# A four-stage convolution network: rounded steps in one in-place ring of 7, half taps, image 0's im2col in two parts, and a place of its own for the last image's x3

## The chip, the cores and the metric

The kernel runs on one core of a Trainium2 chip. The metric is device time in microseconds, from the first to the last instruction of one execution; 2% of it is about 24 us.

## What is computed

Four images of 64 channels, 56 x 56, go through four layers (B = 4):

```python
# L0: 3x3 convolution with sign weights, K = 576 in 36 parts of 16; each partial sum is rounded and clipped
psum = jnp.einsum('blnt,ntc->blnc', A.reshape(B, OH * OW, N, T), X.reshape(N, T, OUT_CHN))
psum_q = _round_ste(jnp.clip(psum / 2.0 ** SHIFT, qn, qp))          # -16 .. 15
acc = psum_q.sum(axis=2).transpose(0, 2, 1)
x = _oa(acc, 8) * 2.0 ** SHIFT * scale                               # wraps to 8 bits
# L1: self-attention over the 3136 pixels (q, k of 8 channels, v of 64), gamma * out + x
# L2: depthwise 3x3 + BN + relu; channels with a small maximum are cut to 0;
#     pointwise 64x64 + BN + relu, cut again
# L3: router on the pooled image picks 2 of 8 experts; each: 3x3 conv to 128, BN, silu, 1x1 conv to 64, BN;
#     shared 1x1 conv + silu; shared + weighted experts + x
```

## The kernel before, in words

Every queue's program is written out in the order in which it is issued; semaphores join the engines. The program is a line of stages: `image_round(-1)`, then for each image b `attention(b)` and `image_round(b)`, then a tail. An image round interleaves three images: layer L0 with q, k and v of image b+1, layer L2 of image b, and the experts (L3) of image e = b-1. So round 0 has no experts, round 3 no L0, and the tail has the experts of image 3 alone. Each round is counted in 80 blocks (`BLOCKS`), one for each fifth of one of the 16 expert convolutions; per block every engine's program says what of the other images stands there (`PLANS`, `QK_AT`, `V_AT`).

L0 of one image is 72 steps (4 chunks of 7 rows of each image half, 18 pairs of K parts each). A *main step* on TensorE (`main_step`) makes one pair's products in a pair of PSUM banks of `work`; ScalarE rounds them to int16 (`round_step`, `rounded`), VectorE clips them to bf16 (`clip`, `clipped`), and TensorE adds them up in bank 0 of `acc` (`sum_step`). At the end of a chunk VectorE wraps and scales (`l0_result`), and TensorE makes q, k (`qk_step`) and v (`values`) of it. The split of q and k into bf16 parts goes ScalarE (`first_part`), VectorE (`qk_left`), ScalarE (`second_part`), GpSimd (`qk_parts`); attention starts when GpSimd has the last k. Main products, q, k, v, pointwise and shared products take turns in the two bank pairs of `work` (`RINGS`, `slot`), and TensorE waits for what was there two turns ago (`slot_free`). `rounded` and `clipped` are two rings of 4; a sum stands three blocks behind its main step (`LAG`).

The main steps read `tiles`, loaded by SP from an im2col copy in DRAM, three steps a load, five loads deep. The im2col of image 0 is made chunk by chunk (`first_split_rows` on VectorE, `first_im2col` on SP), that of a later image at once (`split` on GpSimd, `im2col`). The depthwise taps are nine VectorE instructions over the whole of `dw_y` (`tap`), then `y_relu` on ScalarE. `copy_x3` copies an image's x3 into the two padded places `x3_h` and `x3_v` that the experts' convolutions read; it waits for the convolutions of the image before, since the place is the same.

## Time and profile before

| | us |
|---|---|
| median of 3 runs (1213.36 to 1229.3) | 1220.1 |
| profiled execution | 1222.66 |
| its span, first to last instruction | 1220.9 |
| TensorE, ScalarE, VectorE busy | 1025.9, 823.3, 799.1 |
| mean granted TensorE clock | 0.907 of full |

The profile is of one execution. Busy shares are means over stages that have different limits, so the stages are to be read one by one; an engine that is idle costs something only where others wait for it.

### The profile page before, as it was taken

How to read it: one execution, taken by the hardware profiler on the slowest of the kernel's cores; microseconds unless marked ns; L12 is line 12 of the kernel's file. 1: busy time of each engine (PE TensorE's matmuls, PEld its weight loads, DVE VectorE, ACT ScalarE, POOL GpSimd, SP SyncE). 2: the span in 40 equal slices, each digit the busy share in tenths (PEclk: the TensorE clock that was granted, in tenths of full speed). 3: DMA queues.
4: the chain of work that ended last, by engine and by line, in shares of the span. 5: the costliest groups of instructions: out<-in, count | busy, mean ns of one | idle time of the engine just before them, and what ended most of it. 6: DMA issues, size and time to landing. Idle time of an engine off the chain costs nothing.

```text
span 1220.9 us, 20665 instructions
## 1 busy us (share of the span) xinstructions
PE 1025.9 (84%) x7112; PEld 446.4 (37%) x7112; DVE 799.1 (65%) x1946; ACT 823.3 (67%) x1971; POOL 197.9 (16%) x277
## 2 busy tenths in 40 slices
PE   0665769997776689999898899999888999999498
PEld 0442323333333323334444333344444333344143
DVE  6547449998655389987554599967454899863001
ACT  0444669996665589996566699986666899833111
POOL 0004112225001112223110122210011222200000
PEclk9977769999676779999899899999999799999799
DMA  8993690000434970003231295013330500000500
GB/s 234 231 246 102 241 306 2 1 2 17 113 88 112 327 221 2 1 2 93 76 87 53 58 333 180 2 29 97 100 84 8 117 1 2 1 9 14 116 7 20
DMA packets 94470, 113.98 MB, mean 93 GB/s; under 512 B 8270, under 2 KB 80414, under 8 KB 94366
## 3 DMA queue, kind: packets, MB, share of 16 engines
q1 hardware_dynamic: 91984, 109.79, 33.2%
q10 hardware_dynamic: 2382, 2.88, 0.8%
q8 instruction: 56, 0.92, 0.3%
q14 instruction: 48, 0.39, 0.1%
HBM read 51.10 MB, written 48.11 MB: 81 GB/s over the span
## 4 chain that ended last, share of the span: by engine, by line
PE 28%; ACT 21%; issue 9%; DVE 4%; SPq 1%; DMA 1%; POOL 0%; DVEq 0%; ACTq 0%; POOLq 0%
ACT probs L645 17%; PE acc L947 15%; PE work L790 3%; PE acc L864 2%; PE acc L802 2%; PE acc L963 2%; PE work L823 2%; PE work L853 1%; ACT factor L650 1%; DVE probs L1219 1%; ACT rounded L621 1%; ACT probs L629 1%; DVE clipped L1169 1%; SPq L471 1%; DMA x_hv<-x 1%
## 5 line engine op out<-in xcount | busy, mean ns | idle before, releaser
L645 ACT ACTIVATE probs<-work,neg_max 128x448 f32<-128x448 f32 (+1 forms) x700 | 434.8, 650 | 14.2 <-DVE neg_max L1185 14.2
L1185 DVE TENSOR_REDUCE neg_max<-work 128x1 f32<-128x448 f32 (+1 forms) x700 | 393.4, 615 | 14.3 <-PE work L853 14.3
L864 PE MATMUL acc<-probs,clipped 128*64 128x448 f32 (+3 forms) x1600 | 335.9, 501 | 2.3 <-POOL clipped L589 2.2
L621 ACT ACTIVATE rounded<-work 128x784 int16<-128x784 f32 x288 | 232.7, 819 | 154.7 <-PE work L790 151.8
L853 PE MATMUL work<-k,q 96*64 96x448 bf16 x1372 | 252.1, 387 | 23.0 <-POOL k L575 10.4
L947 PE MATMUL acc<-x_hv,chosen 128*64 128x392 f32 x1280 | 247.8, 502 | 2.3 <-DMA x_hv<-x 2.3
L1169 DVE TENSOR_SCALAR clipped<-rounded 128x784 bf16<-128x784 int16 x288 | 133.7, 475 | 174.0 <-ACT rounded L621 172.2
L790 PE MATMUL work<-tiles,w_lhs 96*64 96x392 bf16 x1152 | 178.2, 389 | 73.5 <-DVE probs L1219 26.6
L853 PEld LDWEIGHTS work<-k,q 96*64 96x64 bf16 x1372 | 78.6, 110 | 290.3 <-ACT probs L645 270.5
L589 POOL TENSOR_TENSOR clipped<-v_bias,v_factor 128x256 f32<-128x256 f32 (+1 forms) x200 | 108.0, 561 | 363.2 <-DVE v_factor L1202 334.2
L645 ACT ACTIVATION_READ_ACCUMULATOR probs<-work,neg_max 128x1 f32 (+1 forms) x700 | 155.1, 222 | 0.0
L802 PE MATMUL acc<-clipped,sel 128*64 128x392 bf16 x576 | 114.8, 386 | 40.1 <-DVE clipped L1169 22.3
L864 PEld LDWEIGHTS acc<-probs,clipped 128*64 128x64 f32 (+1 forms) x1600 | 117.4, 139 | 33.0 <-issue 8.3
L790 PEld LDWEIGHTS work<-tiles,w_lhs 96*64 96x64 bf16 x1152 | 74.4, 125 | 149.4 <-issue 47.2
L947 PEld LDWEIGHTS acc<-x_hv,chosen 128*64 128x64 f32 x1280 | 94.2, 139 | 79.0 <-issue 64.6
L684 ACT ACTIVATE probs<-acc,chosen 128x392 f32<-128x392 f32 x64 | 43.1, 674 | 92.0 <-PE acc L947 92.0
L575 POOL TENSOR_TENSOR q<-probs 96x784 bf16<-96x784 f32 x16 | 26.7, 1671 | 328.1 <-ACT probs L637 328.0
L1219 DVE SCALAR_TENSOR_TENSOR probs<-work,qk_bias,probs 96x784 f32<-96x784 f32 x32 | 33.0, 1030 | 69.6 <-ACT probs L629 69.5
L802 PEld LDWEIGHTS acc<-clipped,sel 128*64 128x64 bf16 x576 | 39.5, 124 | 94.4 <-DVE clipped L1169 61.5
L1348 DVE SCALAR_TENSOR_TENSOR shared<-acc,b_gated,shared 128x392 f32<-128x392 f32 x16 | 9.9, 619 | 92.0 <-PE acc L963 92.0
L823 PE MATMUL work<-x_pad,wqk 128*64 128x392 f32 x256 | 62.1, 610 | 4.4 <-DVE x_pad L1180 3.0
L629 ACT ACTIVATE probs<-work,qk_bias_m,part_mask 96x784 bf16<-96x784 f32 x32 | 32.0, 1001 | 47.2 <-PE work L823 47.2
(177 smaller groups left out, 633.8 us busy)
## 6 DMA issues: line engine op xcount, KB each, us to landing
tiles<-im2col SPq DMA_DIRECT2D x288, 152.2 KB, 2.7
im2col<-parts SPq DMA_DIRECT2D x27, 1218.0 KB, 17.5
x_hv<-x SPq DMA_DIRECT2D x32, 406.0 KB, 7.7
im2col<-parts SPq DMA_DIRECT2D x36, 304.5 KB, 8.7
out<-shared SPq DMA_DIRECT2D x32, 98.0 KB, 2.2
xf<-in_x SPq DMA_DIRECT2D x6, 406.0 KB, 16.4
x_hv<-in_L_conv_w ACTq DMA_DIRECT2D x1, 2304.0 KB, 11.5
xf<-in_x SPq DMA_DIRECT2D x4, 98.0 KB, 3.0
```

Source lines behind the costliest of these rows:

```text
L589: pool.tensor_tensor(v_scaled[0:rows, odd, lo:hi], vt, f, ALU.mult).then_inc(v_ready, 1)
L621: act.activation(rounded[:, n % RING], work[:, at:at + 2, 0:CH], ACT.Copy).then_inc(round_done, 1)
L645: act.activation(probs[0:rows, odd, u], work[0:rows, energy_bank(t % TURN, u), 0:KEYS], ACT.Exp, bias=neg_max[0:rows, odd, u:u + 1], accum ...
L790: mm = pe.matmul(work[C * half:C * half + C, at + h, 0:CH], w0_lhs[:, g, half, :], img[:, h, :, 0:W], start=True, stop=True)
L802: mm = pe.matmul(acc[C * h:C * h + C, L0_BANK, 0:CH], sel[:], clipped[:, n % RING, h], start=(g == 0), stop=(g == NPAIR - 1))
L823: mm = pe.matmul(work[C * half:C * half + C, at + h, 0:CH], lhs[:, C * half:C * half + C], x1[:, s, :], start=True, stop=True)
L853: mm = pe.matmul(work[r:r + C, energy_bank(t % TURN, u), 0:KEYS], queries[:, t * P + r:t * P + r + C], rhs, start=True, stop=True)
L864: mm = pe.matmul(acc[C * h:C * h + C, s, 0:n], v_scaled[0:rows, odd, u, :], probs[0:rows, odd, u, at:at + n], start=(t == 0), stop=(t == N ...
L947: mm = pe.matmul(acc[C * half:C * half + C, CONV_BANK + i % 2, 0:CH], chosen[:, e % 2, ex, to:to + C], taps(src, slice(0, P), at, c + NSUB ...
L1169: dve.tensor_scalar(clipped[:, j % RING], rounded[:, j % RING], QMIN, QMAX, ALU.max, ALU.min)\
L1185: dve.tensor_reduce(neg_max[0:rows, t % 2, u:u + 1], work[0:rows, energy_bank(t % TURN, u), 0:KEYS], AX.X, ALU.max, negate=True).then_inc( ...
L1219: dve.scalar_tensor_tensor(out=rest[:, i % 2], in0=work[0:QROWS, at:at + 2, 0:CH], scalar=qk_bias[:, w:w + 1], in1=h1[:, i % 2], op0=ALU.a ...
```

## The change

- `rounded` and `clipped` become one ring of 7 that is clipped in place; ScalarE now waits for the sum that last read the slot, VectorE for no sum. A sum stands 5 or 6 blocks behind its main step (3 or 4 for the last steps).
- Main steps are spread over 64 blocks of a round by `step_block`; some blocks have two.
- In round 0 the ring of bank pairs has a third place, banks 1 and 2 of `acc` (`DEPTH`), which only the experts' convolutions use in later rounds.
- The im2col of image 0 is made in two parts of 17 and 13 rows; SP's copies of the second part stand between tile loads. The load of w1 is issued at block 6 and its transposes stand at blocks 28 to 42, not 8 to 22.
- Each tap is two instructions of half the rows; `y_relu`, the maxima behind it and the weighing of the experts are spread over blocks.
- The experts' input of image 3 has its own place, `front`, which shares its bytes with `tiles` (done by then); `copy_x3(3)` stands in SP's queue before the last two stores of round 3, and its edges are zeroed in that round.

The core of the diff:

```diff
-LAG = 3
-RING = 4
+RING = 7
...
+def step_block(b, j):
+    if b < 0:
+        return j * 64 // STEPS
+    return (j - 2) * 64 // (STEPS - 2) if j >= 2 else -1
+
+def sum_block(b, j):
+    late = 6 if j % NPAIR == 0 else 5 if j < STEPS - 4 else 4 if j < STEPS - 2 else 3
+    return max([max(step_block(b, j), 0) + late] + ([sum_block(b, j - 1)] if j % NPAIR else []))
...
+DEPTH = {b: 3 if b == 0 else 2 for b in RINGS}
...
-        tiles = sb("tiles", [LROWS, SLOTS, GROUP, 2, SUB], BF16)
+        front = sb("front", [P, 2, PADDED])
+        tiles = front[0:LROWS].rearrange("p a n -> p (a n)").bitcast(BF16)[:, 0:SLOTS * GROUP * 2 * SUB].rearrange(
...
-        clipped = sb("clipped", [P, RING, 2, CH], BF16)
+        clipped = rounded[:].bitcast(BF16)
...
-        x3_h, x3_v = x3_hv[:, 0], x3_hv[:, 1]
+        x3_h, x3_v = [x3_hv[:, 0], front[:, 0]], [x3_hv[:, 1], front[:, 1]]
...
+        def ring_banks(b, kind, i):
+
+            k = RINGS[b].index((kind, i)) % DEPTH[b]
+            return (work[:, 2 * k:2 * k + 2] if k < 2 else acc[:, CONV_BANK:CONV_BANK + 2])[:, :, 0:CH]
...
             def copy_x3(e):
 
                 sp.wait_ge(z_done, e * 2 + 2)
-                if e == 0:
-                    sp.wait_ge(pads_zeroed, 2)
-                else:
+                sp.wait_ge(pads_zeroed, 4 if e == B - 1 else 2)
+                if 0 < e < B - 1:
                     sp.wait_ge(conv_mm, e * NCONV)
...
-                if n >= RING:
-                    act.wait_ge(clip_done, n + 1 - RING)
+                if m >= RING:
+                    act.wait_ge(sum_mm, n + 1 - RING)
...
-            def y_relu(b):
-                act.wait_ge(tap_done, b * KK + KK)
+            def y_relu(b, i):
+                act.wait_ge(tap_done, b * 2 * KK + 2 * KK - 1 + i)
...
             def clip(b, m):
                 j = STEPS * (b + 1) + m
                 dve.wait_ge(round_done, j + 1)
-                if j >= RING:
-                    dve.wait_ge(sum_mm, j + 1 - RING)
...
-            def tap(b, k):
+            def tap(b, k, i):
...
-                    dve.scalar_tensor_tensor(out=dw_y[:], in0=src, scalar=w, in1=dw_y[:],
+                    dve.wait_ge(tap_done, (b * KK + k) * 2 + i - 1)
+                    dve.scalar_tensor_tensor(out=dw_y[:, r0:r0 + n], in0=src, scalar=w, in1=dw_y[:, r0:r0 + n],
```

What this moves is seen best in the engines' own orders. SP's queue at the start, before: `first_im2col` of chunk 0, five tile loads of three DMAs, the im2col of chunks 1 and 2, five loads, chunk 3, the input of image 1, and the rest of the tiles.

```order
L429 DMA im2col<-parts 128x3x406 x9
L451 DMA tiles<-im2col 96x2x406 x15
L429 DMA im2col<-parts 128x3x406 x18
L451 DMA tiles<-im2col 96x2x406 x15
L429 DMA im2col<-parts 128x3x406 x9
L421 DMA xf<-in_x 64x1624
L422 DMA xf<-in_x 64x1624
L451 DMA tiles<-im2col 96x2x406 x42
```

And after (`tiles` has the name of the place it lies in, `front`):

```order
L458 DMA im2col<-parts 128x3x812 x9
L481 DMA front<-im2col 96x2x406 x15
L458 DMA im2col<-parts 128x3x812 x2
L481 DMA front<-im2col 96x2x406 x3
L458 DMA im2col<-parts 128x3x812
L481 DMA front<-im2col 96x2x406 x3
...
L450 DMA xf<-in_x 64x1624
L451 DMA xf<-in_x 64x1624
L481 DMA front<-im2col 96x2x406 x36
```

Nine copies of two chunks stand ahead of the first tile load, and the other nine lie singly between loads. The same queue at the end, from the copies for image 2 on, before:

```order
L471 DMA x_hv<-x 64x1624 x8
L457 DMA x_pad<-x_pad 64x58
L458 DMA x_pad<-x_pad 64x58
L478 DMA out<-shared 64x392 x8
L471 DMA x_hv<-x 64x1624 x8
L478 DMA out<-shared 64x392 x8
```

After:

```order
L501 DMA x_hv<-x 64x1624 x8
L487 DMA x_pad<-x_pad 64x58
L488 DMA x_pad<-x_pad 64x58
L508 DMA out<-shared 64x392 x4
L501 DMA front<-x 64x1624 x8
L508 DMA out<-shared 64x392 x12
```

The eight copies for image 3 went ahead of half of image 2's stores. TensorE's order at the head of round 0, from the last value products of attention 0 on, before (L790 main, L802 sums):

```order
L864 MATMUL acc<-probs,clipped 64x224 x2
L790 MATMUL work<-tiles,w_lhs 64x392 x8
L802 MATMUL acc<-clipped,sel 64x392 x4
L790 MATMUL work<-tiles,w_lhs 64x392 x4
L802 MATMUL acc<-clipped,sel 64x392 x2
```

After (L818 main, L830 sums; `acc` as a main step's output is the third bank pair):

```order
L884 MATMUL acc<-probs,rounded 64x224 x2
L818 MATMUL acc<-front,w_lhs 64x392 x4
L818 MATMUL work<-front,w_lhs 64x392 x8
L818 MATMUL acc<-front,w_lhs 64x392 x4
L818 MATMUL work<-front,w_lhs 64x392 x8
L818 MATMUL acc<-front,w_lhs 64x392 x4
L830 MATMUL acc<-rounded,sel 64x392 x10
L818 MATMUL work<-front,w_lhs 64x392 x4
```

Seven main steps stand ahead of the first sum where two stood.

## Rows read from the trace of the kernel before

**Rows 1.** Stage, its us, busy PE PEld DVE ACT POOL, clock, DMA share, GB/s

```profile
31.50:161.60 130.10, 87.59 (x704) 50.71 (x704) 66.20 (x187) 68.67 (x85) 21.28 (x11) 0.78 0.85 218
...
295.90:431.00 135.10, 89.51 (x616) 41.38 (x616) 75.39 (x143) 75.19 (x94) 22.35 (x12) 0.72 0.54 159
551.20:692.80 141.60, 123.56 (x985) 63.32 (x984) 79.10 (x150) 89.88 (x115) 22.42 (x12) 0.95 0.25 68
813.40:948.50 135.10, 118.69 (x984) 61.16 (x986) 73.72 (x150) 90.87 (x116) 13.39 (x8) 0.99 0.27 72
1069.10:1135.20 66.10, 65.28 (x394) 27.76 (x392) 30.20 (x48) 20.93 (x29) 0.00 (x0) 1.00 0.04 10
```

**Rows 2.** The same view, two stretches of 10 us in image 0

```profile
30.00:40.00 10.00, 6.75 (x36) 3.18 (x36) 5.98 (x50) 3.90 (x5) 0.00 (x0) 1.00 1.13 274
...
140.00:150.00 10.00, 6.88 (x64) 3.41 (x62) 4.18 (x8) 5.97 (x8) 1.67 (x1) 0.84 1.03 398
```

**Rows 3.** Timeline of SP's queue at the start: start us, us, what

```profile
8.36 7.69 SPq L429 DMA_DIRECT2D im2col<-parts  x9
22.22 9.86 SPq L451 DMA_DIRECT2D tiles<-im2col  x15
```

**Rows 4.** Timeline of PE in image 0; in brackets idle time before, and what ended it

```profile
31.54 1.52 PE L790 MATMUL work<-tiles,w_lhs 96*64 96x392 bf16 x8 [13.28 <-DMA tiles<-im2col]
...
66.86 0.87 PE L790 MATMUL work<-tiles,w_lhs 96*64 96x392 bf16 x4 [12.62 <-DMA tiles<-im2col]
...
99.94 0.54 PE L802 MATMUL acc<-clipped,sel 128*64 128x392 bf16 x2 [6.54 <-DVE clipped L1169]
...
109.23 0.53 PE L790 MATMUL work<-tiles,w_lhs 96*64 96x392 bf16 x4
```

**Rows 5.** Waits in round 0, 295.9 to 431: us in total, times, longest us

```profile
ACT rounded L621 <- PE work L790: 37.0, 40, 4.5
...
ACT probs L629 <- PE work L823: 14.4, 8, 5.3
...
PE acc L802 <- DVE clipped L1169: 9.3, 10, 2.1
...
PE work L790 <- DVE probs L1219: 6.2, 5, 1.5
...
PE acc L802 <- DVE probs L1176: 4.8, 3, 3.3
PE work L790 <- DVE v_bias L1229: 4.8, 3, 2.2
```

**Rows 6.** Timeline of DVE at the head of round 0

```profile
297.72 5.95 DVE L1169 TENSOR_SCALAR clipped<-rounded 128x784 bf16<-128x784 int16 x3
...
305.87 0.35 DVE L1169 TENSOR_SCALAR clipped<-rounded 128x784 bf16<-128x784 int16 x1
```

**Rows 7.** Timeline of PE at the end of round 0: the first energy product

```profile
430.98 1.33 PE L853 MATMUL work<-k,q 96*64 96x448 bf16 x6 [4.88 <-POOL k L575]
```

**Rows 8.** Timeline of PE in round 2

```profile
859.99 0.87 PE L790 MATMUL work<-tiles,w_lhs 96*64 96x392 bf16 x4 [3.27 <-DVE probs L1219]
```

**Rows 9.** Timeline of PE and SP: shared product of round 3, then that of the tail

```profile
1069.07 2.86 PE L932 MATMUL work<-x_hv,sh_cut 128*64 128x392 f32 x16
...
1137.72 10.28 SPq L471 DMA_DIRECT2D x_hv<-x  x8
...
1147.84 5.50 PE L932 MATMUL work<-x_hv,sh_cut 128*64 128x392 f32 x16 [12.69 <-DMA x_hv<-x]
1155.60 3.21 PE L947 MATMUL acc<-x_hv,chosen 128*64 128x392 f32 x12 [2.26 <-DMA x_hv<-x]
```

**Rows 10.** Groups of instructions: busy us, mean ns of one, idle before

```profile
L621 ACT ACTIVATE rounded<-work 128x784 int16<-128x784 f32 x288 | 232.7, 819 | 154.7 <-PE work L790 151.8 <-DVE clipped L1169 2.2
...
L1258 DVE SCALAR_TENSOR_TENSOR dw_y<-x_pad,dw_w,dw_y 128x1568 f32<-128x1568 f32 x32 | 59.1, 1846 | 0.3
...
L766 PE MATMUL acc<-ident,x_hv 128*64 128x128 f32 x128 | 11.7, 323 | 0.0
```

More of the change, by code:

```diff
@@ L553, in split @@
                 if n == 1:
-                    for s in range(NSUB):
+                    for s in range(2):
                         pool.wait_ge(im_first[s], 16 * KK)
@@ L671, in shared_silu @@
             def shared_silu(b, e, i):
-                at = slot(b, "shared", i)
                 if i == 0 and e > 0:
@@ L696, in image_round @@
                 for m in range(BLOCKS):
-                    if ahead and m < STEPS and (b < 0 or m >= 2):
-                        round_step(b, m)
+                    for j in MAINS[b][m] if ahead else ():
+                        round_step(b, j)
                     if e >= 0 and m % NBLK == 0 and m > 0:
@@ L789, in main_step @@
                     for half in range(2):
[L790 removed]
+                        mm = pe.matmul(out[C * half:C * half + C, h], w0_lhs[:, g, half, :],
                                        img[:, h, :, 0:W], start=True, stop=True)
@@ L829, in values @@
                 pe.wait_ge(x1_done, NSUB * (b + 1) + s + 1)
-                slot_free(b, "v", s)
-                bank, k = slot(b, "v", s), 0
+                ring_free(b, "v", s)
+                out, k = v_bank(b, s), 0
                 for lo, hi in V_TILES[s]:
@@ L975, in image_round @@
                     if ahead:
-                        sums(b, m)
-                        if m < STEPS and (b < 0 or m >= 2):
-                            main_step(b, m)
+                        for j in SUMS[b][m]:
+                            sum_step(b, j)
+                        for j in MAINS[b][m]:
+                            main_step(b, j)
                     if e >= 0:
@@ L1356, in image_round @@
                 ahead, e = b < B - 1, b - 1
+                if b >= 0 and ahead:
+                    clip(b, 0)
+                    clip(b, 1)
                 for m in range(BLOCKS):
-                    if ahead and m > QK0 - 3 and (m - (QK0 - 2)) % NPAIR == 0:
-                        l0_result(b, (m - (QK0 - 2)) // NPAIR)
-                    if ahead and m < STEPS:
-                        clip(b, m)
+                    if ahead and m in X1_AT[b]:
+                        l0_result(b, X1_AT[b][m])
+                    for j in MAINS[b][m] if ahead else ():
+                        clip(b, j)
                     if b < 0:
@@ L1365, in image_round @@
                         plan = PLANS[b]
-                        if m in plan.taps:
-                            tap(b, plan.taps.index(m))
-                        if m == plan.kept:
+                        for k in range(2 * KK):
+                            if m == plan.taps[k]:
+                                tap(b, k // 2, k % 2)
+                        if m in (plan.kept, plan.kept + 1):
+                            y_top(b, m - plan.kept)
+                        if m == plan.kept + 1:
                             y_kept(b)
```

265 lines of the change are left out of this document (136 added, 129 removed).

## The prediction

> **What bounds the kernel now.** I read the stages first [rows 1]: the windows are cut where the work of an image begins or ends. Four attention stages, which the change does not touch, lie between the image rounds. In rounds 1 and 2 (551.2 to 692.8 and 813.4 to 948.5) TensorE is busy 123.6 of 141.6 and 118.7 of 135.1 us, so there is little to take. In round 0 (295.9 to 431.0), with no expert convolution to interleave, TensorE has 89.5 us in 135.1, over half of the time at a granted clock of 1.2 GHz (mean 0.72 of 2.4), and ScalarE and VectorE 75 each. Nobody is the bound: three engines wait for each other in turn. The loop of image 0 (31.5 to 161.6) is the same, with DMA on top. The waits of round 0 name the loop [rows 5]: ScalarE waits 37.0 us for main products; TensorE waits 9.3 for clips, 6.2 for the bank that VectorE's remainder of q and k reads, 4.8 for the bank of the values and 4.8 for the first step of `l0_result`. Then the two places where everything stands still: image 0, where TensorE waits 13.28 and 12.62 us for tiles [rows 4], and the end, where the copies of x3 for the last image start at 1137.7, after round 3 [rows 9], and TensorE waits 12.69 and 2.26 us for them.
>
> **The last copies.** Moved ahead of two stores in SP's queue and into a place of their own, they can start once `z_relu` of image 3 is done, halfway through round 3, and take 10.3 us to issue and some 18 to land (1137.7 to 1155.6 [rows 9]). Round 3 has 66 us [rows 1] and DMA is 0.04 busy there, so they end well before 1135.2. The queue's next entry, the store of chunk 2, waits at most those 10 us and nobody waits for it before the last `shared_silu`. The last image then needs only its shared product, 2.86 us as in round 3 against 5.50 at the cold clock [rows 9]: convolutions begin at 1135.2 + 2.9 = 1138.1 and not 1155.6, 17.5 less, and with no idle stretch before them their first part need not run at 1.2 GHz, another 1. The four memsets of the new place's edges go to VectorE, idle for half of round 3. Together **-18.5** (-16 to -20). If the cover were gone (copies no earlier) the whole 18.5 stays.
>
> **Image 0.** Its first product moves later: the first part has 17 rows where the first chunk had 10, so the five split steps (about 3 us) grow by 2; the nine copies carry 5.6 MB for 2.8 (128 x 3 x 812 elements of 2 bytes each). Packets double from 812 to 1624 bytes. The trace has 274 GB/s while 812-byte packets fill the engines and 398 with the 3248-byte ones of image 1 [rows 2], both at a DMA share over 1. Time per packet on one of 16 engines is thus 47 and 131 ns; on the straight line between, 1624 bytes take 75, 346 GB/s (an estimate), and 5.6 MB 16.2 us. Before, 8.36 to 22.22 went on the first 2.8 MB [rows 3], 10.2 at 274 GB/s and 3.6 for latency and parameters; now 10.9 + 16.2 + 3.6 = 30.7. The first tiles took 9.3 us from there to the product at 31.54 [rows 3, 4], with the 2.4 MB of w1 in the way; w1 now comes later, and I take 3.8 from the tiles of round 0. First product at 34.5, **+3**. By the Trainium skill (DMA: Bandwidth & Descriptors, Specifications) transfers of 512 B and more run at line rate, which speaks against any gain from longer packets: each half would take 20.5 us and not 16.2, and image 0 would end some 8 us later than I say; the two rates of rows 2 speak for the line.
>
> From 30.7 DMA has twelve tile loads (5.6 MB, 812-byte packets, 20.5 us), the second half (16.2) and w1 (7), 44 us, then latency and the first tile of chunk 2: main step 36 at about 82. TensorE alone would be there sooner, so this is DMA-bound. Before, it was at 109.2 [rows 4], after a second 12.62 us wait for tiles and 6.54 us for a clip. That is 27 less. But some of what stood before step 36 now comes behind it: six of the eight w1 transposes (16 matmuls each, 11.7 us busy for all eight [rows 10]), 8.8 us of which I let 3 fall into waits, and GpSimd's split of image 1, which stops VectorE: three clips in round 0 took 5.95 us where one alone takes 0.35 [rows 6]. It cost TensorE 9.4 us before; with sums 5 steps behind, and not 3, I take 4. Fewer waits for clips give 1 back. So 82 + 52.4 (109.2 to 161.6) + 5.8 + 4 - 1 = 143, and 18 less than 161.6; 1 goes to what I have left out. Taken: **-17** (-6, if 1624-byte packets gain nothing and the split costs all of 9, to -27).
>
> **Round 0.** A third pair of banks (`DEPTH` 3) takes away the waits for q, k and value banks (6.2 + 4.8), the 7-deep in-place ring and the later sums take away those for clips (9.3), and half taps (1.85 us each, now two of about 0.95 [rows 10]) let VectorE in between. What then paces it? ScalarE: 70 rounds at 0.82 [rows 10], and q, k and relu work, 75 us in all, in the order of the program. It keeps its idle time at the head (2.5), for q and k products (14.4 less the last one's 5.3 [rows 5]; I take 7), about 4 for second parts, 6 for the cut, pointwise, logit and gate hops, 3 at chunk ends, and the tail from the last sums to the first energy product, which has the same order as before and ends with a 4.88 us wait for GpSimd's k [rows 7]: 12 of idle in all. 75 + 35 = 110; TensorE at 1.2 GHz for part of it adds some: 113, **-22**. Bounds: 89.5 us busy at 0.72 is 64 at the full clock and, were all of it clock-bound, 129 at 1.2 GHz throughout, when TensorE would pace the round (-6); with a clock mostly full ScalarE's 75 and some 27 of idle give 102 (-33). The new wait of a round for its slot costs nothing: ScalarE's step j waits for sum j-7, which stands ahead of main step j on TensorE.
>
> **Rounds 1 and 2.** 70 main steps now lie in 64 blocks and not in 70. Two waits go: 3.27 us for q's bank behind `y_relu`, which stood before ScalarE's second part while the last whole tap ran [rows 8], and about 1.4 of the third `l0_result` as expert weighing is split. Round 1 also loses 1.6 us of clip waits at its head. Against that, main steps 2 and 3 now stand before the first convolution, ahead of the shared silu's end (1 us), and some eight blocks hold two main steps, with only one convolution between a bank's use and its reuse (0.3 each). Both rounds: 2 x 4.7 + 1.6 - 2 x 3.4 = 4.2, **-4** (-14, if round 1's 0.95 clock comes up to round 2's 0.99, to +8). In each, TensorE's own work is the floor.
>
> **Sum.** The profiled execution took 1222.66 us (span 1220.9), 2.6 above the median of 1220.1. 1222.7 - 18.5 - 17 - 22 - 4 = 1161.2, or **1161**.
>
> **Rivals.**
> Clock and DMA hold: round 0 is left with TensorE at 1.2 GHz, image 0 with 274 GB/s, and packing costs rounds 1 and 2 ScalarE's slack (90 us busy of 135 [rows 1]). For it: round 0 had half of its time at that clock. For round 0 I take -10, between its bound and the forecast. 1222.7 - 18.5 - 6 - 10 + 4 = 1192. Chance 0.18.
> Clock rises: denser steps keep TensorE at 2.4 GHz, as in round 2. 1222.7 - 19 - 27 - 33 - 14 = 1130. For it, the dense rounds 1 and 2 ran at 0.95 and 0.99; against, round 0 stays sparser than these. Chance 0.20.
> The early copies don't come early, as something in round 3 (the store in front, `z_relu`) holds SP: 1161 + 18.5 = 1180. Against it: the pointwise products of image 3 stand at block 45 of 80, near 1107. Chance 0.06.
> Slower: the clip writes over what it reads. If that costs VectorE its rate, down to a tap's (1.85 us for 1568 elements, so 0.92 for 784, and 0.57 more than 0.35), 72 clips add 41 us to VectorE's 66 to 79 in each of four loops, which makes it the bound in round 0 (116, some +20 over 113), costs image 0 about 20 and rounds 1 and 2 some 17 each: 1161 + 74 = 1235. It turns the sign from a clip of about 0.8 us. Nothing in this trace shows a clip in place. The Trainium skill (VectorE: DVE Perf Modes, What auto-detection actually checks) lets element size, step and place of the operands pick the mode; that both are the same bytes is none of its conditions. By it the clip stays at 0.35 and this rival falls; no row shows it, so it keeps 0.04.
>
> **How the numbers follow.** Forecast 0.52 (its own range 1140 to 1180), rivals 0.18, 0.20, 0.06 and 0.04. A range for 8 in 10 takes in the two clock cases to their middles: 1128 to 1196. About 2% is what a measurement of this kernel can tell from no change, here 1196. Faster by more: the forecast, the risen clock, the late copies and two thirds of the held clock, 0.88 to 0.9: 0.88; within 2%, 0.08; slower 0.04.
>
> **What would show it.** After: convolutions of the last image within 4 us of the last product of round 3; first main step at 33 to 36, no tile wait over 8 us before step 36, and that step at 76 to 90; the first energy product at 150 to 170 and not 176.5; round 0 at 102 to 122 us with no TensorE wait for q, k or value banks; rounds 1 and 2 within 8 us of before; clips at 0.36. I am wrong in the sum if image 0 is DMA-bound to the end, if round 0's TensorE sits at 1.2 GHz and paces it, or if packed blocks starve rounds 1 and 2.

## The result and the profile after

The changed kernel takes 1157.4 us (median of 3 runs, 1156.3 to 1161.7) where the kernel before took 1220.1: a ratio of 0.949, 95% interval 0.938 to 0.960. Its profiled execution took 1161.7 us with a span of 1160.0, at a mean granted clock of 0.945 (0.907 before). 60.9 us of span are gone. Cut at the same instructions in both traces, the stages stand so:

| stage | before | after | predicted change | measured |
|---|---|---|---|---|
| up to the first main product | 31.5 | 34.5 | +3 | +3.0 |
| from there to the first energy product | 145.0 | 121.4 | -20 (with the row above -17) | -23.6 (-20.6) |
| round 0 | 135.1 | 112.9 | -22 | -22.2 |
| round 1 | 141.6 | 139.1 | rounds 1 and 2: -4 | -2.5 |
| round 2 | 135.1 | 140.0 | | +4.9 |
| round 3, last copies, tail | 151.8 | 132.1 | -18.5 | -19.7 |
| four attention stages | 480.8 | 480.0 | 0 | -0.8 |

The same stage view as [rows 1], of after (from, to, us, then the busy time of PE, PEld, DVE, ACT and POOL, the granted clock, DMA share, GB/s): image 0, rounds 0, 1, 2 and 3, the last image's convolutions.

```profile
34.50:155.90 121.40, 86.78 (x760) 49.81 (x762) 68.84 (x196) 73.81 (x91) 24.74 (x13) 0.90 0.81 258
...
275.90:388.80 112.90, 79.82 (x618) 40.82 (x616) 76.67 (x152) 71.74 (x94) 22.55 (x12) 0.79 0.63 185
...
508.40:647.50 139.10, 121.55 (x984) 65.01 (x984) 80.37 (x158) 88.09 (x115) 22.43 (x12) 0.98 0.27 70
...
767.90:907.90 140.00, 121.66 (x984) 65.03 (x984) 74.67 (x158) 89.30 (x116) 13.39 (x8) 0.98 0.26 69
...
1027.90:1093.70 65.80, 65.02 (x392) 27.98 (x394) 30.84 (x61) 20.92 (x29) 0.00 (x0) 1.00 0.28 61
...
1096.50:1153.80 57.30, 57.30 (x350) 24.57 (x346) 3.76 (x6) 11.95 (x17) 0.00 (x0) 1.00 0.06 14
```

Round 0 gained on two accounts: TensorE's idle time fell from 45.6 (135.1 less 89.5 busy) to 33.1 us, and its busy time for the same work by 9.7, at a clock of 0.79 instead of 0.72. Round 2 went the other way on both: 1.9 us more idle, 3.0 more busy, at a clock of 0.98 instead of 0.99.

The tail answers to [rows 9]. SP's queue and TensorE in after: the copies, the last image's shared product, its first convolutions.

```profile
1067.98 10.76 SPq L501 DMA_DIRECT2D front<-x  x8
```

```profile
1093.74 2.81 PE L952 MATMUL work<-front,sh_cut 128*64 128x392 f32 x16
1096.38 3.79 PE L968 MATMUL acc<-front,chosen 128*64 128x392 f32 x22
```

The copies are issued 26 us before the shared product, which no bracket precedes: it waits for nothing, and runs in 2.81 us instead of 5.50.

TensorE in image 0, to be set beside [rows 4]; the brackets hold the idle time before the row and what ended it.

```profile
34.53 1.52 PE L818 MATMUL work<-front,w_lhs 96*64 96x392 bf16 x8 [14.38 <-DMA front<-im2col]
...
83.53 0.39 PE L797 MATMUL acc<-ident,x_hv 128*64 128x128 f32 x1 [1.22 <-DVE table L1167]
...
88.54 0.39 PE L797 MATMUL acc<-ident,x_hv 128*64 128x128 f32 x1 [1.58 <-DVE table L1167]
...
93.72 0.49 PE L797 MATMUL acc<-ident,x_hv 128*64 128x128 f32 x1 [2.69 <-DVE table L1167]
```

The first row holds the only tile wait left in this profile; the second one, 12.62 us before, is gone (other runs with this image 0 have at most 2.2 us of further tile waits). Main step 36 comes at 84.2. New are three waits for the copies of the w1 table, made by VectorE around the time when GpSimd splits image 1.

The waits in round 0 (us in all, times, longest), against [rows 5]:

```profile
ACT rounded L650 <- PE work L818: 12.3, 9, 2.5
...
ACT rounded L650 <- PE acc L818: 7.5, 4, 4.8
PE acc L830 <- DVE probs L1197: 7.3, 3, 3.1
...
PE work L873 <- POOL k L606: 4.9, 1, 4.9
...
PE acc L830 <- DVE rounded L1190: 3.4, 5, 1.1
...
PE work L859 <- DVE probs L1239: 2.5, 2, 1.2
...
PE work L818 <- DVE v_bias L1249: 2.4, 1, 2.4
```

ScalarE waits 19.8 us for main products instead of 37.0, and TensorE 3.4 for clips instead of 9.3. The forecast that no wait for the banks of q, k and the values would be left did not come true. Main steps (L818) wait for them 3.6 us, where they waited 11.0; but over all the lines that end on L1239 and L1249 it is 9.0 us, where 13.6 were, since q, k and value products wait in their place. TensorE's waits for l0_result's first step (L1197) rose from 4.8 to 7.3.

Clips and half taps, against [rows 10] (busy us, mean ns):

```profile
L1190 DVE TENSOR_SCALAR rounded<-rounded 128x784 bf16<-128x784 int16 x288 | 140.6, 497 | 127.1 <-ACT rounded L650 126.8
L1279 DVE SCALAR_TENSOR_TENSOR dw_y<-x_pad,dw_w,dw_y 128x784 f32<-128x784 f32 x64 | 64.5, 1028 | 0.0
```

Why round 2 got slower shows in its largest wait. ScalarE, VectorE and TensorE between 859 and 864 us:

```profile
859.10 1.28 ACT L695 ACT_TABLE_LOAD   x1
```

```profile
861.52 0.37 DVE L1190 TENSOR_SCALAR rounded<-rounded 128x784 bf16<-128x784 int16 x1 [2.61 <-ACT rounded L650]
...
863.05 0.22 DVE L1339 TENSOR_SCALAR route<-route 1x2 f32<-1x2 f32 x1
863.19 0.55 DVE L1197 TENSOR_SCALAR probs<-acc 128x392 int32<-128x392 f32 x1
```

```profile
863.88 0.52 PE L830 MATMUL acc<-rounded,sel 128*64 128x392 bf16 x4 [3.42 <-DVE probs L1197]
```

With the later sums the third l0_result (block 52) stands right behind top_two (block 51) on VectorE. ScalarE makes the exponential for top_two behind a table load, and the next rounding behind both; so VectorE first waits 2.61 us for that rounding. Then come top_two's small steps, which end at 863.27, and then l0_result's first step frees the bank that the next sum needs. TensorE stands still for 3.42 us at a clock of 1.00, and then works for 7 us at a mean of 0.53, nearly all of it at 1.2 GHz (same columns as the stages):

```profile
860.00:864.00 4.00, 0.58 (x6) 0.15 (x4) 2.24 (x11) 2.18 (x5) 0.00 (x0) 1.00 1.00 245
864.00:871.20 7.20, 7.20 (x34) 3.59 (x33) 2.09 (x7) 2.36 (x3) 0.00 (x0) 0.53 0.03 8
```

Round 1 has the same wait at 600.1 us, 3.42 long. In the kernel before, the wait for the third l0_result of round 2 was 2.03 us and ended at 911.26; the clock behind it stayed at 1.00:

```profile
911.00:920.00 9.00, 7.91 (x84) 4.92 (x86) 4.05 (x9) 5.64 (x8) 1.52 (x1) 1.00 0.01 2
```

The runs below test this reading.

### The profile page after: what moved, and what is told of

Its sections match the earlier page's. It is cut to its first block, busy times and chain, and to the rows that moved or that the text cites. A ratio compares the mean times of both kernels' runs of the same rounds, so it can differ in the third digit from the quotient of the medians.

```text
span 1160.0 us, 20367 instructions
## 1 busy us (share of the span) xinstructions
PE 1000.2 (86%) x7112; PEld 444.5 (38%) x7112; DVE 800.9 (69%) x1976; ACT 815.6 (70%) x1971; POOL 197.9 (17%) x277
## 3 DMA queue, kind: packets, MB, share of 16 engines
q1 hardware_dynamic: 84464, 109.79, 33.1%
## 4 chain that ended last, share of the span: by engine, by line
PE 31%; ACT 22%; issue 9%; DVE 4%; POOL 0%; DVEq 0%; ACTq 0%; POOLq 0%
ACT probs L673 17%; PE acc L968 16%; PE work L818 3%; PE acc L884 3%; PE work L843 2%; PE acc L984 2%; PE work L873 2%; PE acc L830 1%; ACT rounded L650 1%; ACT factor L678 1%; DVE rounded L1190 1%; PE work L952 1%; PE work L930 1%; DVE probs L1239 1%; ACT probs L657 1%
## 5 line engine op out<-in xcount | busy, mean ns | idle before, releaser
L884 PE MATMUL acc<-probs,rounded 128*64 128x448 f32 (+3 forms) x1600 | 334.6, 500 | 2.4 <-POOL rounded L620 2.1
L1190 DVE TENSOR_SCALAR rounded<-rounded 128x784 bf16<-128x784 int16 x288 | 140.6, 497 | 127.1 <-ACT rounded L650 126.8
L818 PE MATMUL work<-front,w_lhs 96*64 96x392 bf16 x1056 | 152.2, 366 | 55.4 <-DVE probs L1239 18.9
L968 PE MATMUL acc<-x_hv,chosen 128*64 128x392 f32 x960 | 189.9, 499 | 0.0
L620 POOL TENSOR_TENSOR rounded<-v_bias,v_factor 128x256 f32<-128x256 f32 (+1 forms) x200 | 107.8, 560 | 368.9 <-DVE v_factor L1223 332.5
L884 PEld LDWEIGHTS acc<-probs,rounded 128*64 128x64 f32 (+1 forms) x1600 | 116.8, 138 | 32.9 <-issue 7.9
L830 PE MATMUL acc<-rounded,sel 128*64 128x392 bf16 x576 | 101.8, 360 | 25.2 <-DVE probs L1197 21.7
L818 PEld LDWEIGHTS work<-front,w_lhs 96*64 96x64 bf16 x1056 | 65.6, 117 | 122.7 <-issue 51.3
L1239 DVE SCALAR_TENSOR_TENSOR probs<-work,qk_bias,probs 96x784 f32<-96x784 f32 x29 | 29.9, 1030 | 59.8 <-ACT probs L657 59.8
L1279 DVE SCALAR_TENSOR_TENSOR dw_y<-x_pad,dw_w,dw_y 128x784 f32<-128x784 f32 x64 | 64.5, 1028 | 0.0
L830 PEld LDWEIGHTS acc<-rounded,sel 128*64 128x64 bf16 x576 | 39.2, 117 | 64.2 <-issue 40.6
## 6 DMA issues: line engine op xcount, KB each, us to landing
front<-im2col SPq DMA_DIRECT2D x288, 152.2 KB, 3.2
```

The costliest lines, as they stand in the source:

```text
L620: pool.tensor_tensor(v_scaled[0:rows, odd, lo:hi], vt, f, ALU.mult).then_inc(v_ready, 1)
L818: mm = pe.matmul(out[C * half:C * half + C, h], w0_lhs[:, g, half, :], img[:, h, :, 0:W], start=True, stop=True)
L830: mm = pe.matmul(acc[C * h:C * h + C, L0_BANK, 0:CH], sel[:], clipped[:, j % RING, h], start=(g == 0), stop=(g == NPAIR - 1))
L884: mm = pe.matmul(acc[C * h:C * h + C, s, 0:n], v_scaled[0:rows, odd, u, :], probs[0:rows, odd, u, at:at + n], start=(t == 0), stop=(t == N ...
L968: mm = pe.matmul(acc[C * half:C * half + C, CONV_BANK + i % 2, 0:CH], chosen[:, e % 2, ex, to:to + C], taps(src, slice(0, P), at, c + NSUB ...
L1190: dve.tensor_scalar(clipped[:, m % RING], rounded[:, m % RING], QMIN, QMAX, ALU.max, ALU.min)\
```

## The experiments

Each time is a median; the ratio is to runs of the kernel before on the same chip. Spans of stages are from the profiled run. For the stages that an edit leaves alone the runs give a measure of chance: image 0 takes 117.6 to 121.4 us with the same instructions, an attention stage 119.0 to 120.9, and round 0 111.8 to 112.9 us in five runs, but 109.5 in a sixth. The kernel before took 1213 to 1225 us beside these runs, so a few microseconds between the times of two runs on different chips show little, and the stages decide.

### Copies late again

```diff
-                if b == B - 1:
-                    copy_x3(b)
...
+            copy_x3(B - 1)
             for c in range(NSUB):
                 store(B - 1, c)
```

> The x3 copies of the last image keep their own place but are issued behind round 3's two stores again, as before. My theory: the place alone is worth nothing, the earlier issue is worth all of the 17.5 us that went between round 3 and the last convolutions, and the warm start another 1 to 2. So the gap of 2.9 us goes back to about 20, and the time from 1157 to 1175 (ratio to the kernel before 0.963). Rival: the convolutions of the last image start early for some other reason (the shorter shared product, fewer queue entries ahead of them); then the gap grows by less than 6 us and the time is 1163 or less.

Measured: 1177.4 us, ratio 0.970 (0.966 to 0.974). SP and TensorE at the end of round 3:

```profile
1092.19 10.80 SPq L501 DMA_DIRECT2D front<-x  x8
...
1102.25 4.91 PE L951 MATMUL work<-front,sh_cut 128*64 128x392 f32 x16 [12.63 <-DMA front<-x]
...
1110.04 2.23 PE L967 MATMUL acc<-front,chosen 128*64 128x392 f32 x6 [2.88 <-DMA front<-x]
```

The waits of before are back (12.69 and 2.26 there), the stretch from round 3's start to the shared product grows by 12.8 us and the rest by 6.8. The early issue is worth all of what the tail had gained.

### Two pairs of banks in round 0

```diff
-DEPTH = {b: 3 if b == 0 else 2 for b in RINGS}
+DEPTH = {b: 2 for b in RINGS}
```

> Round 0 goes back from three pairs of banks to two; the ring of 7, the later sums and the half taps stay. My theory: the third pair took away the waits of TensorE for the banks of q, k and the values, which were 6.2 and 4.8 us, so that round 0 grows from 112.9 by about 11 to 124 and the total goes from 1157 to 1168. Rival: those waits overlapped with others and the ring with the later sums gave nearly all of the 22 us; then round 0 grows by at most 3, and the time is 1160 or less. Image 0 and rounds 1 and 2 are unchanged by either.

Measured: 1164.0 us, ratio 0.959 (0.955 to 0.963). Round 0:

```profile
271.70:389.20 117.50, 83.65 (x616) 38.18 (x614) 77.07 (x152) 72.93 (x94) 22.69 (x12) 0.80 0.60 177
```

117.5 against 112.9: the third pair is worth 4.6, between the two forecasts and well under mine. TensorE's waits in this round for the banks of q, k and the values:

```profile
PE work L818 <- DVE probs L1239: 7.1, 6, 1.5
...
PE work L818 <- DVE v_bias L1249: 3.9, 3, 2.4
```

With two pairs the main steps wait 11.0 us for these banks, as in the kernel before; with three they wait 3.6. Yet TensorE's idle time is 33.9 us here and 33.1 with three pairs: other waits took their place. The rest of the 4.6 us, 3.8, is TensorE's busy time (83.7 against 79.8), at nearly the same mean clock; why, no run tells.

### Sums three blocks behind everywhere

```diff
-    late = 6 if j % NPAIR == 0 else 5 if j < STEPS - 4 else 4 if j < STEPS - 2 else 3
+    late = 4 if j % NPAIR == 0 else 3
```

> The sum of a step stands 3 blocks behind its main products again (4 for the first of a chunk), where after has 6 to 3; the ring stays at 7, the third pair and the half taps stay. My theory: the waits of TensorE for clips (9.3 us in round 0 before, and 6.5 in image 0 while GpSimd's split stops VectorE) went because the sums stand later, so that they come back: round 0 +9, image 0 +4, rounds 1 and 2 about +1, time 1171. Rival: the deeper ring alone let ScalarE and VectorE run ahead, and where the sum stands does not matter: within 3 us of 1157. A gain is possible in the tails of image 0 and of each round, where the sums would end earlier: at most 2 us each.

Measured: 1143.7 us, ratio 0.942 (0.938 to 0.946): faster than after, where I had expected 14 us slower. Image 0 and round 1:

```profile
34.00:159.20 125.20, 88.85 (x758) 50.64 (x758) 69.22 (x196) 73.95 (x91) 24.76 (x13) 0.89 0.82 257
512.70:642.10 129.40, 118.00 (x984) 62.39 (x984) 80.55 (x158) 88.14 (x115) 22.46 (x12) 1.00 0.29 75
```

My theory holds for image 0 (125.2, and 122.9 in a later run with the same sums, against the 117.6 to 121.4 of the others), fails for round 0 (113.6 against 112.9), and in rounds 1 and 2 the later sums cost some 10 us each (129.4 and 129.2). That fits the wait behind top_two, since the third l0_result then stands at block 50; but it could be the later sums in general.

### One step to a block in rounds 1 and 2

```diff
     if b < 0:
         return j * 64 // STEPS
+    if b > 0:
+        return j if j >= 2 else -1
```

> In rounds 1 and 2 the 70 main steps stand one to a block again, at blocks 2 to 69 after two at the head, and not in 64 blocks. The round 2 of after is 4.9 us slower than before and round 1 only 2.5 faster. My theory: the packing did it, since blocks with two main steps have one convolution between a bank's use and its reuse, and the third step of l0_result now falls right behind top_two, for whose end it waits 3.42 us on VectorE in both rounds, with a stretch at 1.2 GHz behind it. So rounds 1 and 2 lose 4 to 6 us each: time 1146 to 1150. Rival: the extra cost is that of the half taps (two times 1.03 us against 1.85) and of TensorE's own clock; then both rounds stay within 2 us of 139 and 140, or get slower, because the sums of the last chunk end six blocks later: 1155 to 1165.

Measured: 1140.9 us, ratio 0.940 (0.936 to 0.944); rounds 1 and 2 take 130.8 us each, 8 and 9 less. Here the third l0_result stands at block 59, well behind the router. TensorE's busy time fell to 117.3 in round 1; at the end of round 2 it waits 3 us for the last silu, which was 0.8 in after:

```profile
886.84 0.88 PE L986 MATMUL acc<-probs,chosen 128*64 128x392 f32 x4 [3.04 <-ACT probs L712]
```

The half taps are not the cost. But packing is not shown to be it either: the run before this one kept the packing and was as fast. What both have in common is the third l0_result away from the router.

### Only the third chunk's sums three blocks behind

```diff
+    if b > 0 and j // NPAIR == 2 and j % NPAIR > 5:
+        late = 3
```

> As after, but in rounds 1 and 2 the last twelve sums of the third chunk stand 3 blocks behind their products and no longer 5, so that its l0_result stands at block 50, ahead of top_two, and not at 52, behind it. The chunk ends of the other three chunks and the packing stay. With all sums at 3 (the run before) rounds 1 and 2 took 129.4 and 129.2 us where after has 139.1 and 140.0. Theory A, the collision: the one wait of 3.42 us behind top_two, and the stretch at 1.2 GHz behind it, are the main cost, so rounds 1 and 2 lose 5 to 8 us each, and the time goes from 1157 to 1143. Theory B, the late sums in general: every chunk's products come later and meet something (the v_bias and q and k waits of 0.7 to 1.2 us each); then this one place gives a third or less of the 10, some 3 us a round at most: 1151 or more.

Measured: 1144.3 us, ratio 0.941 (0.935 to 0.947). Rounds 1 and 2, and l0_result of the third chunk on VectorE in round 1:

```profile
503.60:635.70 132.10, 118.07 (x982) 64.71 (x984) 80.34 (x158) 88.06 (x115) 22.41 (x12) 1.00 0.28 73
756.60:889.60 133.00, 118.16 (x982) 64.69 (x984) 74.59 (x158) 89.23 (x116) 13.41 (x8) 1.00 0.28 73
```

```profile
592.38 0.15 DVE L1331 TENSOR_REDUCE route<-route 1x1 f32<-1x8 f32 x1
592.45 0.54 DVE L1199 TENSOR_SCALAR probs<-acc 128x392 int32<-128x392 f32 x1
```

It now stands ahead of the wait for the exponential. This one place gives 7.0 of the 10 us in each round, 3.5 of them as busy time, with the clock at 1.00: the collision is the main cost. The other 3 go with the later sums of the other chunks.

### Sums three blocks behind in rounds 1 and 2 alone

```diff
+    if b > 0:
+        late = 4 if j % NPAIR == 0 else 3
```

> As after, but with the sums 3 blocks behind (4 for the first of a chunk) in rounds 1 and 2 alone; image 0 and round 0 keep the later sums. My theory after the first four runs: the later sums pay in image 0 (118 to 121 us against 125.2 with all at 3), are worth nothing in round 0 (112.9 against 113.6) and cost 10 us each in rounds 1 and 2. Then image 0 takes 119, round 0 113, rounds 1 and 2 129 each, and the time is 1137 to 1139. Rival: the gain of rounds 1 and 2 hangs on how round 0 ended (clock, order of loads); then they stay near 139 and the time near 1157.

Measured: 1137.5 us, ratio 0.935 (0.929 to 0.941). Image 0, round 1 and round 2:

```profile
34.10:152.20 118.10, 82.31 (x758) 47.97 (x758) 68.73 (x196) 73.71 (x91) 24.72 (x13) 0.95 0.86 266
504.70:634.10 129.40, 118.03 (x984) 62.58 (x984) 80.51 (x158) 88.06 (x115) 22.46 (x12) 1.00 0.28 75
754.20:883.30 129.10, 117.78 (x984) 63.75 (x984) 74.68 (x158) 89.17 (x116) 13.41 (x8) 1.00 0.29 75
```

As expected: the stages choose their own lag, and what they gain adds up. Round 0 stays at 112.9.

### Five places of the ring

```diff
+USED = 5
...
-                if m >= RING:
-                    act.wait_ge(sum_mm, n + 1 - RING)
-                act.activation(rounded[:, m % RING], ring_banks(b, "main", m), ACT.Copy).then_inc(round_done, 1)
+                if m >= USED:
+                    act.wait_ge(sum_mm, n + 1 - USED)
+                act.activation(rounded[:, m % USED], ring_banks(b, "main", m), ACT.Copy).then_inc(round_done, 1)
```

The clip and the sum index likewise, and the sums stand three blocks behind everywhere.

> The sums at 3 blocks everywhere, as in the third run, and of the ring's seven places only five are used (fewer places with two steps in a block would stop the loop). The kernel before had four and one step to a block. Theory A: the depth of the ring lets ScalarE run ahead of the sums and gave a good part of the 22 us of round 0, since neither the third pair (5 us) nor the later sums (1) did; so round 0 goes from 113.6 to 118 to 122, image 0 by as much, and the time from 1143 to 1152 to 1160. Theory B: the depth never bound (a step's slot was free before its product was done), so that nothing changes by more than 1 us in any stage; then the half taps, between which VectorE gets to its clips, are left as the cause: 1143.

Measured: 1144.6 us, ratio 0.942 (0.936 to 0.948), against 1143.7 with all seven places. Round 0:

```profile
276.90:390.20 113.30, 78.28 (x616) 39.99 (x614) 76.17 (x152) 71.88 (x94) 22.54 (x12) 0.79 0.62 181
```

113.3 against 113.6; image 0 takes 122.9 against 125.2. Places beyond five give nothing. Four, as before, were not run with the packing; that they would stop the loop is not shown.

### The halves of a tap together

```diff
-    Plan(tuple(2 + 2 * k for k in range(2 * KK)), 38, 39, 42, (44, 46), 51, 53, 55, 57, 59),
-    Plan(tuple(2 + 4 * k // 3 for k in range(2 * KK)), 26, 27, 30, (32, 34), 47, 49, 51, 53, 55),
+    Plan(tuple(2 + 4 * (k // 2) for k in range(2 * KK)), 38, 39, 42, (44, 46), 51, 53, 55, 57, 59),
+    Plan(tuple(2 + 8 * (k // 2) // 3 for k in range(2 * KK)), 26, 27, 30, (32, 34), 47, 49, 51, 53, 55),
```

The plan of round 2 is changed as that of round 1.

> As after, but the two halves of a depthwise tap stand one right behind the other, where whole taps stood (four blocks apart in round 0, two or three in rounds 1 and 2), so that a clip can wait for 2.06 us of taps and not for 1.03. Theory A: the halves, spread out, let VectorE clip in time; then round 0 loses 6 to 10 us of its 22, rounds 1 and 2 two each (waits for clips of 1.4 us and for y_relu return), and the time goes from 1157 to 1168. Theory B: with 5 blocks between a product and its sum and a ring of 7 the clip has enough slack for 2 us of tap; then within 2 us of 1157, or less, as VectorE switches less.

Measured: 1162.8 us, ratio 0.956 (0.950 to 0.962). Rounds 0, 1 and 2:

```profile
272.10:385.60 113.50, 77.64 (x616) 39.31 (x618) 77.11 (x152) 71.66 (x94) 24.72 (x12) 0.82 0.62 180
504.90:647.10 142.20, 122.87 (x984) 65.60 (x984) 80.29 (x158) 88.43 (x115) 22.29 (x12) 0.96 0.26 68
767.60:906.30 138.70, 118.45 (x985) 63.58 (x983) 74.12 (x158) 89.57 (x116) 13.40 (x8) 1.00 0.27 70
```

0.6 more in round 0, 3.1 more in round 1, 1.3 less in round 2: theory B within what the stages vary, and round 1 alone a hint of A. Round 2 takes 138.4 us in two other runs with the instructions of after, so its 1.3 is chance. The spread of the halves has not brought round 0's gain; taps in one piece were not run.

### Round 0 with four parts undone; image 0 in four parts

On top of the run with the sums three blocks behind in rounds 1 and 2:

```diff
-DEPTH = {b: 3 if b == 0 else 2 for b in RINGS}
+DEPTH = {b: 2 for b in RINGS}
+USED = {-1: 7, 0: 5, 1: 7, 2: 7}
...
+    if b >= 0:
+        late = 4 if j % NPAIR == 0 else 3
...
-    Plan(tuple(2 + 2 * k for k in range(2 * KK)), 38, 39, 42, (44, 46), 51, 53, 55, 57, 59),
+    Plan(tuple(2 + 4 * (k // 2) for k in range(2 * KK)), 38, 39, 42, (44, 46), 51, 53, 55, 57, 59),
...
-    return (0, 2 * ROWS + 3) if s == 0 else (2 * ROWS + 3, HIN)
+    return 0 if s == 0 else ROWS * s + 3, min(ROWS * s + ROWS + 3, HIN)
```

The copies, waits and tile loads of image 0 follow the four parts in the order that the kernel before had.

> Two changes, each in a stage of its own, on top of the ninth run's sums (3 blocks behind in rounds 1 and 2). In round 0 four of the change's parts are undone together: two pairs of banks, sums 3 blocks behind, five of the ring's places, the halves of a tap together; the 72 steps still lie in 64 blocks. One by one these cost 4.6, 0.7, 0 and 0.6 us, which leaves 16 of the 22 us without an owner. Theory A: they cover for each other, and with all four gone round 0 goes from 112.9 to 125 to 135. Theory B: they add up, and the packing holds the rest: 118 to 120. In image 0 the im2col goes back from two parts to four (first product after 10 rows, packets of 812 bytes), w1 stays late. Theory A, as in the prediction: the first product comes 3 us earlier, at 31.5, but the packets cost DMA and tiles are late again, so that the first energy product moves from 152 (156 in after) to 158 to 163. Theory B: image 0 is not bound by DMA after its first product, the packets do not matter, and the first energy product comes 2 to 3 us earlier than 152.

Measured: 1159.5 us, ratio 0.954 (0.947 to 0.960). Round 0:

```profile
285.20:403.60 118.40, 80.97 (x618) 38.11 (x616) 75.94 (x152) 73.22 (x94) 22.39 (x12) 0.81 0.59 172
```

118.4: the four parts together are worth 5.5 us, near what they are worth one by one (4.6, 0.7, 0 and 0.6). Theory B. Image 0, TensorE, and the stretch of the long wait:

```profile
24.71 1.52 PE L821 MATMUL work<-front,w_lhs 96*64 96x392 bf16 x8 [6.80 <-DMA front<-im2col]
66.15 0.86 PE L821 MATMUL work<-front,w_lhs 96*64 96x392 bf16 x4 [22.61 <-DMA front<-im2col]
```

```profile
50.00:66.00 16.00, 0.00 (x0) 0.00 (x0) 0.00 (x0) 0.00 (x0) 0.00 (x0) 0.50 1.12 240
```

The first product comes 10 us earlier, and then everything waits for tiles for 22.6; the first energy product comes at 165.1 and not at 152.2. Theory A, and more of it than I had expected: with four parts in this order image 0 waits for DMA. Two things are undone together here, the length of the packets and the order of SP's queue, where 18 copies stand ahead of the sixth tile load; what each costs alone is not shown. From the rates, the 5.6 MB of these copies take 23 us at 240 GB/s and 15 at the 365 that 1624-byte packets reach in after, so that the packets would make some 8 of the 22.6 us (an estimate).

### Round 0 unpacked as well; w1 first

```diff
+    if b == 0:
+        return j if j >= 2 else -1
...
-    Plan(tuple(2 + 2 * k for k in range(2 * KK)), 38, 39, 42, (44, 46), 51, 53, 55, 57, 59),
+    Plan(tuple(2 + 4 * (k // 2) for k in range(2 * KK)), 36, 37, 39, (41, 42), 47, 49, 51, 53, 55),
...
+USED = {-1: 7, 0: 4, 1: 7, 2: 7}
...
-        W1_AT = 28
+        W1_AT = 8
```

The load of w1 stands at the head of ScalarE's queue; image 0 is in two parts; the rest as in the run before.

> As the run beside it in round 0, and there the packing undone too: the steps one to a block, four places of the ring, taps and router at the blocks that the kernel before had. Everything of the change that reaches round 0 is then undone but the clip in place and the halves of a tap, still two instructions. Under theory A of the run beside it (the parts cover for each other) round 0 is at 125 to 135 there already and moves by less than 4 here. Under theory B (the packing holds the rest) it goes from 118 to 120 there to 131 to 136 here. If it stays under 125 here, the clip in place or something outside the round is the owner. In image 0 the im2col is in two parts as in after, and w1 is loaded first and transposed at blocks 8 to 22, as in the kernel before. Theory A: its 2.4 MB stand ahead of the im2col again and the six transposes leave the stretch of GpSimd's split, where TensorE waits 1.2 to 4.3 us for each of two or three copies of the w1 table; first product at 36 to 39, first energy product at 152, the two cancel. Theory B: w1 fits beside the first im2col, which waits for x; first product stays at 34 and the first energy product comes at 145 to 148.

Measured: 1160.4 us, ratio 0.955 (0.949 to 0.961). Round 0, and the first product:

```profile
278.00:406.80 128.80, 80.80 (x616) 38.15 (x614) 76.34 (x152) 74.35 (x94) 22.35 (x12) 0.78 0.54 159
```

```profile
39.33 1.52 PE L822 MATMUL work<-front,w_lhs 96*64 96x392 bf16 x8 [19.59 <-DMA front<-im2col]
```

10.4 us come back with the packing (and the plan and ring place that go with it): it holds about half of round 0's gain, less than theory B had, which put the round at 131 to 136. TensorE's idle time is now 48.0 us, as much as the 45.6 before. What is missing to 135.1 is busy time: 80.8 us at 0.78 here, 89.5 at 0.72 before. The parts still in place are not only the clip in place and the second instruction of each tap, but also the finer spread of `y_relu`, its maxima and the weighing of the experts; why the clock is higher with them, or after this image 0, no run here tells. In image 0, w1 first costs 5.2 us up to the first product and gives nothing back behind it (119.0 against 118.1): the first energy product comes at 158.4, later than either theory has it.

### Third pair for the end of image 0

```diff
+    if b > 0:
+        late = 4 if j % NPAIR == 0 else 3
...
-DEPTH = {b: 3 if b == 0 else 2 for b in RINGS}
+PAIR_OF = {b: [i % (3 if b == 0 else 2) for i in range(len(RINGS[b]))] for b in RINGS}
+THIRD = RINGS[-1].index(("main", next(j for j in range(STEPS) if step_block(-1, j) >= 46)))
+PAIR_OF[-1] = [i % 2 if i < THIRD else (i - THIRD + 2) % 3 for i in range(len(RINGS[-1]))]
...
-            k = RINGS[b].index((kind, i)) % DEPTH[b]
+            k = PAIR_OF[b][RINGS[b].index((kind, i))]
```

> The ninth run (1137.5 us: sums 3 blocks behind in rounds 1 and 2), and in image 0 a third pair of banks from block 46 on, when the set-up of w1 is done with them. There TensorE still waits 1.66, 1.12, 1.43 and 1.22 us for banks that the remainder of q and k and the values hold, 5.4 in all from 113 us on. My theory: as in round 0, where the third pair gave 4.6, most of that goes: image 0 3 to 5 us shorter, the time 1133 to 1135. Rival: there, tiles of image 1 are being written at a DMA share near 1 and ScalarE paces the steps, so that the waits only change their name: 1136 to 1138.

Measured: 1132.9 us (1131.2 to 1138.1), ratio 0.927 (0.923 to 0.930). The size is as expected, the place isn't: image 0 gained 0.8 (118.1 to 117.3). 3.4 came in round 0, whose instructions are those of the ninth run, 112.9 us there:

```profile
270.20:379.70 109.50, 73.87 (x616) 37.99 (x614) 76.66 (x152) 71.45 (x94) 22.46 (x12) 0.86 0.64 186
```

Busy time 73.9 instead of 79.7 at a clock of 0.86 instead of 0.79. In image 0 the rival is right; that the third pair there caused the higher clock of round 0 is not shown.

### k before the values

```diff
-    return (at + 2, at + 4, at + 6) if s < NSUB - 1 else (at + 1, at + 2, at + 3)
+    return (at + 2, at + 4, at + 6) if s < NSUB - 1 else (at + 1, at + 3, at + 2)
```

> The run beside it, and after the last chunk of each image the products stand in the order q, k, values and no longer q, values, k. Each energy product waits for the last k (4.88 us of TensorE's time at the end of image 0 and of round 0). My theory: k's chain of four hops starts 1.2 us earlier, the length of the values' product, and VectorE's two value steps no longer stand ahead of k's remainder: image 0 and round 0 each lose 0.8 to 1.5, rounds 1 and 2 nothing, as the convolutions cover the chain; 1.5 to 3 us in all, so 1131 to 1133. Rival: k's first part then stands right behind q's on ScalarE, ahead of q's second part, and k still waits for GpSimd, which has q before it: within 0.5 of the run beside it.

Measured: 1131.5 us (1129.9 to 1134.1), ratio 0.925 (0.922 to 0.928). Image 0 takes 116.2 and not 117.3, round 0 109.3 and not 109.5; the wait for k is hardly shorter than the 4.88 before:

```profile
149.74 1.34 PE L880 MATMUL work<-k,q 96*64 96x448 bf16 x8 [4.70 <-POOL k L613]
```

The 1.4 us between the two medians are less than their spread: inconclusive. The two last kernels are the fastest here, some 2.5% below after.

## Why the prediction was right, and where it was wrong

**The last copies: right**, -18.5 against -19.7, and the run with the late copies gives it back.

**Image 0: near in size, wrong in its limit.** The +3 at the start is right, and its parts are large: two parts instead of four put the first product off by 9.8 us (24.7 to 34.5), and w1 behind instead of ahead brings back 4.8 (39.3 to 34.5) or, with four parts, 6.8 (31.5 to 24.7). The step that failed is "so this is DMA-bound" up to main step 36: DMA is busy, at a share of 1.05 from 34 to 84 us, but TensorE waits for no tile after the first. What it waits for from 34.5 to 84.2 us is roundings (4.4 us), banks of q, k and the values (2.1), the w1 table (1.2) and l0_result (1.1). That the step comes at 84.2, near the 82 of the sum over DMA, is luck. In the kernel before it stood at 107.45; the row at 109.23, which the prediction takes for it, is step 38:

```profile
107.45 0.87 PE L790 MATMUL work<-tiles,w_lhs 96*64 96x392 bf16 x4
```

So the step came 23.2 us earlier and not 27. Behind it the terms were too large: from step 36 to the first energy product 69.1 us became 71.7, 2.6 more and not the 8.8 that I took for w1, the split and the clips. That outweighs the later step and leaves the 3.6 us beyond the forecast. With four parts, in the old order of the queue, tiles do bind, as the run above shows. The packet rates lie on the side that I took. In after, while hardly anything but the first half's 1624-byte packets moves:

```profile
20.00:28.00 8.00, 0.14 (x1) 0.06 (x1) 5.89 (x10) 0.00 (x0) 0.00 (x0) 1.00 1.07 365
```

365 GB/s, against an estimate of 346, and 274 with 812 bytes in [rows 2], all at a share over 1; the stretch of the four-part run above, with 240, is mostly 812-byte packets too, though 0.47 of its 3.84 MB are w1's. The Trainium skill (DMA: Bandwidth & Descriptors, Specifications) has transfers of 512 B and more at line rate; these rows differ, and the measurement decides: from 812 to 1624 bytes the rate grows by a third (274 to 365).

**Round 0: right in size, wrong in its owners.** The step that failed is that the third pair "takes away the waits for q, k and value banks" and that their 11 us are then time won. The main steps' waits for these banks did go from 11.0 to 3.6 us, but others took their place, TensorE's idle time differs by 0.8 us with and without the pair, and the pair is worth 4.6. That "the 7-deep in-place ring and the later sums take away those for clips" is half so: these did fall, but ring and sums are worth under 1 us each in time, the spread of the half taps 0.6. The packing, to which I gave no term in round 0, holds 10.4 with what goes with it. And 9.7 of the 22.2 us are not waiting at all but TensorE's busy time at a higher clock, which I had only as a bound. So that -22 met -22.2 is luck: some 6 us, by which the run with round 0 unpacked (128.8) is still shorter than the kernel before (135.1), have no owner among the runs. Their cause stays open; they are TensorE's busy time, not its waits.

**Rounds 1 and 2: wrong sign.** -4 was forecast and +2.4 came, inside the range of -14 to +8. The 3.27 us wait behind y_relu is gone as forecast (no wait on L1239 in round 2 is over 0.92 us), but the "about 1.4 of the third `l0_result`" turned round: from 2.03 to 3.42 us, since the later sums moved it behind top_two. That and the clock stretch behind it cost 7 us a round. I had not set the new block numbers of the sums beside those of the router. (Six blocks hold two main steps, and not the eight of the sum.)

**The sum** is near (61.5 us less forecast, 60.9 of span measured) because image 0's 3.6 us more, the tail's 1.2, the attentions' 0.8 and round 0's 0.2 made up for the 6.4 us of rounds 1 and 2: errors that cancel, not a sum that was understood.

**Rivals.** The clip in place costs no rate: 497 ns in the mean against 475, with a median of 364 ns in both kernels. By the Trainium skill (VectorE: DVE Perf Modes, What auto-detection actually checks) the mode goes by element size, step and place of the operands, which are as before; the trace agrees. The copies came early. Clock and DMA neither held nor rose throughout: the clock of round 0 went from 0.72 to 0.79, and that of rounds 1 and 2 was 0.98 where it had been 0.95 and 0.99.

## What to carry to other kernels

When instructions move by a table of blocks, write down for each engine what the new neighbours are: a step that lands behind another one's wait for a third engine can cost that whole wait and more, whatever it costs by itself. Waits listed for one stage are not a sum that can be earned; undo the parts in the stage one by one and all together before crediting any. A setting that pays in one stage may cost in another, so give each stage its own: the later sums gain in image 0, do nearly nothing in round 0, and cost 10 us in each of rounds 1 and 2.

## What the hardware showed

- A tap of half the size costs 1.03 us, more than half of the whole one's 1.85: twice 1.028 less 1.846 leaves 0.21 us of each instruction that does not shrink with its size.
- The table load ahead of the router's exponential takes 1.28 us; in rounds 1 and 2 of after it is part of the chain for which TensorE waits 3.42 us, by way of a rounding and VectorE.
- Behind a stand of 3.42 us TensorE was granted a mean clock of 0.53 for 7 us; behind one of 2.03 us, in the kernel before, 1.00.
- Round 0 took 112.9 and 109.5 us with the same instructions, at clocks of 0.79 and 0.86.
